# Expert batches: every class rounded up to 128 rows instead of 256, in 36 tiles a pass for 39

### Which function is being tuned?

```
x = x + 0.5 * ffn(layernorm(x))
x = x + attn(layernorm(x))
x = x + 0.5 * ffn(layernorm(x))

def ffn(x):                       # 8 experts, 128 -> 512 -> 128
    h = mod(int32(x[:, 0] + x[:, 1]), 8)        # the class of a row
    for e in 0..7:
        w = 0.5 if e in (h, (h + 1) % 8) else 0
        y += w * (relu(x @ W1[e] + b1[e]) @ W2[e] + b2[e])
```

### What was edited?

Each class is cut into tiles of 256 rows as far as whole ones go, and the rest of it into blocks of 128, rounded up. The number of whole tiles is fixed at PURE = 32 - 7 = 25 (there are at least so many; those beyond are treated as blocks). The 71 - 50 = 21 blocks left make ten tiles of two blocks, each block with experts of its own, and one tile of a single block: 36 tiles a pass. `layout` sets the order: three pure tiles, then two pure ones and a mixed one in turn, and last the single block. The tables are stored by block, `tile.at` says where a tile's entries lie, and PE's and VectorE's `load` take twice as many numbers in every tile. In a mixed tile, layer 1 runs block by block with matmuls of 128 columns, and layer 2 takes its weights by block. The sort gains the steps that tell whole tiles from the rest. The diff below is cut to what the prediction speaks of.

```diff
-    NJ = N // FT + E - 1
-    NB = NJ * SUB
+    NB = N // P + E - 1
+    NJ = (NB + SUB - 1) // SUB
+    LAST = NB - (NJ - 1) * SUB
+    PURE = N // FT - (E - 1)
+    MIXED = NJ - PURE
...
+        def layout(j):
+
+            m = max(0, j - (NJ - 3 * MIXED) + 1) // 3
+            is_pure = j < NJ - 3 * MIXED or (j - (NJ - 3 * MIXED)) % 3 < 2
+            return (j - m, True) if is_pure else (PURE + m - 1, False)
...
-                load, held = table(PE_E, tab_w[:].rearrange("p j e -> p (j e)"), 2, (E - 1) * WS), {}
+                load, held = table(PE_E, tab_w[:].rearrange("p j e -> p (j e)"), 2 * SUB, (E - 1) * WS), {}
...
-                    for c in range(CH):
-                        hi = w1v[:, bass.ds(held[tile.j][e] + c * P, P)]
-                        lo = w1v[:, bass.ds(held[tile.j][e] + DFF + c * P, P)]
-                        o = H[e][:, c, :]
-                        nc.tensor.matmul(o, hi, xhi[tile.k][:], start=True, stop=False)
-                        nc.tensor.matmul(o, hi, xlo[tile.k][:], start=False, stop=False)
-                        ins = nc.tensor.matmul(o, lo, xhi[tile.k][:], start=False, stop=True)
+                    for s in range(1 if tile.pure else tile.subs):
+                        at, tok = held[tile.j][2 * s + e], slice(0, FT) if tile.pure else slice(s * P, (s + 1) * P)
+                        for c in range(CH):
+                            hi = w1v[:, bass.ds(at + c * P, P)]
+                            lo = w1v[:, bass.ds(at + DFF + c * P, P)]
+                            o = H[e][:, c, tok]
+                            nc.tensor.matmul(o, hi, xhi[tile.k][:, tok], start=True, stop=False)
+                            nc.tensor.matmul(o, hi, xlo[tile.k][:, tok], start=False, stop=False)
+                            ins = nc.tensor.matmul(o, lo, xhi[tile.k][:, tok], start=False, stop=True)
...
                     for c in range(CH):
-                        w = w2v[:, bass.ds(held[tile.j][e] + c * 2 * P, 2 * P)]
-                        wh = w2v[:, bass.ds(held[tile.j][e] + c * 2 * P, P)]
-                        for s in range(SUB):
-                            tok = slice(s * P, (s + 1) * P)
+                        for s in range(tile.subs):
+                            at, tok = held[tile.j][e if tile.pure else 2 * s + e], slice(s * P, (s + 1) * P)
+                            w = w2v[:, bass.ds(at + c * 2 * P, 2 * P)]
+                            wh = w2v[:, bass.ds(at + c * 2 * P, P)]
...
-                link(v.tensor_scalar(n8_i[:], n8[:], float(FT - 1), None, ALU.add))
-                link(v.tensor_scalar(n8_i[:], n8_i[:], 8, 8, ALU.arith_shift_right, ALU.arith_shift_left))
+                link(v.tensor_copy(n8_i[:], n8[:]))
+                link(v.tensor_scalar(n8_i[:], n8_i[:], 8, None, ALU.arith_shift_right))
+                link(v.tensor_copy(p8[:], n8_i[:]))
+                link(v.tensor_tensor_scan(whole[:, 1:E + 1], ones_row[:, 0:E], p8[:], 0.0, ALU.mult, ALU.add))
+                link(v.tensor_scalar(whole[:, 1:E + 1], whole[:, 1:E + 1], float(PURE), None, ALU.min))
+                link(v.tensor_tensor(p8[:], whole[:, 1:E + 1], whole[:, 0:E], ALU.subtract))
+                v.scalar_tensor_tensor(out=from8[:], in0=p8[:], scalar=float(FT), in1=t8[:, 0:E], op0=ALU.mult, op1=ALU.add)
+                v.scalar_tensor_tensor(out=sh8[:], in0=whole[:, 0:E], scalar=float(FT), in1=t8[:, 0:E], op0=ALU.mult,
+                                       op1=ALU.subtract)
+                link(v.scalar_tensor_tensor(out=n8[:], in0=p8[:], scalar=-float(FT), in1=n8[:], op0=ALU.mult, op1=ALU.add))
+                v.tensor_tensor(later[:], posv[:], each(from8[:]), ALU.is_ge)
+                link(v.tensor_scalar(n8_i[:], n8[:], float(P - 1), None, ALU.add))
+                link(v.tensor_scalar(n8_i[:], n8_i[:], 7, None, ALU.arith_shift_right))
                 link(v.tensor_copy(n8[:], n8_i[:]))
-                link(v.tensor_tensor_scan(pc[:, 1:E + 1], ones_row[:, 0:E], n8[:], 0.0, ALU.mult, ALU.add))
-                link(v.tensor_tensor(sh8[:], pc[:, 0:E], t8[:, 0:E], ALU.subtract))
-                link(v.tensor_tensor(posv[:], posv[:], sh8[:].rearrange("p (e a) -> p e a", a=1).to_broadcast([P, E, NT]),
-                                     ALU.add))
+                v.tensor_scalar(move8[:], whole[:, 1:E + 1], -float(FT), float(PURE * FT), ALU.mult, ALU.add)
+                link(v.tensor_tensor_scan(parts[:, 1:E + 1], ones_row[:, 0:E], n8[:], 0.0, ALU.mult, ALU.add))
+                link(v.scalar_tensor_tensor(out=move8[:], in0=parts[:, 0:E], scalar=float(P), in1=move8[:], op0=ALU.mult,
+                                            op1=ALU.add))
+                v.tensor_tensor(posv[:], posv[:], each(sh8[:]), ALU.add)
+                link(v.tensor_tensor(later[:], later[:], each(move8[:]), ALU.mult))
+                link(v.tensor_tensor(posv[:], posv[:], later[:], ALU.add))
...
-                load = table(DVE_E, tab_b2[:], 1, (E - 1) * D)
+                load = table(DVE_E, tab_b2[:], SUB, (E - 1) * D)
```

More of the change, by code:

```diff
@@ L256, in of_slot @@
         def of_slot(k):
-            return (NJ - k + SLOTS - 1) // SLOTS
+            return sum(SUB if j < NJ - 1 else LAST for j in range(k, NJ, SLOTS))
+        def layout(j):
+            m = max(0, j - (NJ - 3 * MIXED) + 1) // 3
+            is_pure = j < NJ - 3 * MIXED or (j - (NJ - 3 * MIXED)) % 3 < 2
+            return (j - m, True) if is_pure else (PURE + m - 1, False)
+        assert sorted(layout(j)[0] for j in range(NJ)) == list(range(NJ)) and layout(NJ - 1) == (NJ - 1, False)
         class Tile:
@@ L265, in __init__ @@
                 self.k, self.slot = j % 2, j % SLOTS
+                self.subs = SUB if j < NJ - 1 else LAST
+                self.cols = self.subs * P
+                self.at, self.pure = layout(j) if 0 <= j < NJ else (j, True)
             def __add__(self, n):
@@ L473, in _ @@
                 for m in range(AHEAD):
-                    gather(Tile(r, m), places[:, m, :])
+                    gather(Tile(r, m))
                 pool.wait_ge(back_ready, 1 + r)
                 for j in range(NJ + BEHIND):
-                    tile, idx = Tile(r, j), places[:, j + AHEAD, :]
+                    tile = Tile(r, j)
                     if j + AHEAD < NJ:
@@ L756, in step @@
                             pe.wait_ge(xlo_ready, tile.done())
-                        for s in range(SUB):
+                        for s in range((tile + 1).subs):
                             ins = nc.tensor.transpose(XTP[:, s * P:(s + 1) * P], xn[(tile + 1).k][:, s, :], ident[:])
@@ L991, in residual @@
                         dve.wait_ge(scat[tile.slot], (tile + -SLOTS).moved())
-                    for s in range(SUB):
-                        ins = v.tensor_tensor(O[tile.slot][:, s, :], G[tile.slot][:, s, 0:D], b2e, ALU.add)
+                    for s in range(tile.subs):
+                        ins = v.tensor_tensor(O[tile.slot][:, s, :], G[tile.slot][:, s, 0:D],
+                                              b2v[:, bass.ds(at[0 if tile.pure else s], D)], ALU.add)
                     ins.then_inc(res_done, 1)
                 def collect(tile):
-                    o = O[tile.slot][:]
+                    o, y = O[tile.slot][:, 0:tile.subs, :], Y[tile.k][:, 0:tile.subs, :]
                     dve.wait_ge(y_ready, tile.done())
-                    v.scalar_tensor_tensor(out=o, in0=Y[tile.k][:, :, 0:P], scalar=scl[:, 2:3], in1=o, op0=ALU.mult,
+                    v.scalar_tensor_tensor(out=o, in0=y[:, :, 0:P], scalar=scl[:, 2:3], in1=o, op0=ALU.mult,
                                            op1=ALU.add).then_inc(y_half, 1)
                     dve.wait_ge(y_half, tile.done())
-                    v.scalar_tensor_tensor(out=o, in0=Y[tile.k][:, :, P:2 * P], scalar=scl[:, 2:3], in1=o,
+                    v.scalar_tensor_tensor(out=o, in0=y[:, :, P:2 * P], scalar=scl[:, 2:3], in1=o,
                                            op0=ALU.mult, op1=ALU.add).then_inc(o_ready, 1)
```

94 lines of the change are left out of this document (59 added, 35 removed).

### What did one profiled run look like?

The page is one execution under the profiler, slowest core; times in us unless marked ns, Lnnn a source line. Parts: engine busy times, 40 slices in busy tenths (PEclk is TensorE's granted clock), DMA queues, the critical chain, the costliest instruction groups (busy, mean ns, idle before and its releaser), DMA issues.

```text
span 634.1 us, 15601 instructions
## 1 busy us (share of the span) xinstructions
PE 560.7 (88%) x5193; PEld 470.6 (74%) x5193; DVE 450.9 (71%) x1022; ACT 316.7 (50%) x526; POOL 351.0 (55%) x436
## 2 busy tenths in 40 slices
PE   0289899999999999984799838999999999999994
PEld 0146699999999999971466626589999999999993
DVE  6894677777777777764876769377777777777773
ACT  2355555555555555520987400165555555555551
POOL 2043757777777677451006610437776777777635
PEclk9997999999999999995999969799999999999998
DMA  9997111111212212107303360111111111221200
GB/s 244 324 204 98 44 37 51 52 47 53 48 48 52 41 36 48 27 29 187 80 1 68 68 135 1 29 32 47 53 48 47 52 54 48 50 51 43 34 19 13
DMA packets 46426, 41.89 MB, mean 66 GB/s; under 512 B 6485, under 2 KB 39595, under 8 KB 46354
## 3 DMA queue, kind: packets, MB, share of 16 engines
q1 hardware_dynamic: 35378, 21.65, 15.4%
q0 software_dynamic: 9984, 18.81, 12.1%
q10 hardware_dynamic: 992, 0.44, 0.4%
HBM read 23.93 MB, written 18.74 MB: 67 GB/s over the span
## 4 chain that ended last, share of the span: by engine, by line
PE 75%; DVE 9%; issue 4%; ACT 3%; DMA 3%; POOL 3%; SPq 2%; POOLq 0%; DVEq 0%
PE ps L740 20%; PE ps L722 11%; PE ps L724 10%; PE ps L723 10%; PE ps L742 10%; PE ps L704 3%; PE ps L758 3%; PE ps L654 2%; SPq L343 2%; DMA X<-in_L_attn_x 1%; DVE X L1055 1%; DVE bn L1034 1%; PE ps L664 1%; POOL G L458 1%; PE ps L804 1%
## 5 line engine op out<-in xcount | busy, mean ns | idle before, releaser
L984 DVE SCALAR_TENSOR_TENSOR hlo<-ps,hhi 128x1024 f16<-128x1024 f32 x156 | 190.9, 1225 | 108.8 <-ACT hhi L563 108.8
L563 ACT ACTIVATE hhi<-ps 128x1024 f16<-128x1024 f32 x156 | 159.4, 1023 | 183.0 <-PE ps L724 183.0
L740 PE MATMUL ps<-w2s,hhi 128*128 x1248 | 222.1, 273 | 0.0
L742 PE MATMUL ps<-w2s,hlo 128*128 x1248 | 214.1, 219 | 0.0
L458 POOL DMA_INDIRECT G<-rows,places x156 | 155.5, 997 | 101.7 <-issue 49.4
L722 PE MATMUL ps<-xhi,w1s 128*128 128x256 f16 x624 | 170.3, 273 | 2.6 <-DVE xlo L979 2.1
L723 PE MATMUL ps<-xlo,w1s 128*128 128x256 f16 x624 | 170.2, 273 | 0.0
L724 PE MATMUL ps<-xhi,w1s 128*128 128x256 f16 x624 | 170.2, 273 | 0.0
L740 PEld LDWEIGHTS ps<-w2s,hhi 128*128 128x128 f16 x1248 | 121.8, 98 | 13.7
L742 PEld LDWEIGHTS ps<-w2s,hlo 128*128 128x128 f16 x1248 | 122.1, 98 | 1.7
L465 POOL DMA_INDIRECT out<-O,places x78 | 78.4, 1005 | 43.0 <-issue 33.2
(11 more groups left out here) (216 smaller groups left out, 517.6 us busy)
## 6 DMA issues: line engine op xcount, KB each, us to landing
rows<-X SPq DMA_DIRECT2D x2, 2080.0 KB, 22.9
rows<-X SPq DMA_DIRECT2D x4, 1040.0 KB, 7.4
X<-in_L_attn_x SPq DMA_DIRECT2D x8, 512.0 KB, 8.0
X<-x1d SPq DMA_DIRECT2D x8, 512.0 KB, 7.2
G<-rows,places POOLq DMA_INDIRECT x156, 2.6
w1r<-in_L_ffn_W SPq DMA_DIRECT2D x1, 2048.0 KB, 11.4
x1d<-O,places POOLq DMA_INDIRECT x78, 2.3
out<-O,places POOLq DMA_INDIRECT x78, 2.3
```

The costliest lines, as they stand in the source:

```text
L563: nc.scalar.activation(hhi[tile.k][e][:], H[e], ACT.Relu).then_inc(hi_done[e], 1)
L740: nc.tensor.matmul(Y[tile.k][:, s, :], hhi[tile.k][e][:, c, tok], w, start=first, stop=False, skip_group_check=True)
L742: ins = nc.tensor.matmul(Y[tile.k][:, s, 0:P], hlo[tile.k][e][:, c, tok], wh, start=False, stop=(e == 1 and c == CH - 1), skip_group_check ...
L984: v.scalar_tensor_tensor(out=hlo[tile.k][e][:], in0=H[e], scalar=0.0, in1=hhi[tile.k][e][:], op0=ALU.max, op1=ALU.subtract).then_inc(lo_do ...
```

### How long did it take before?

| what | us |
|---|---|
| median of three runs | 633.6 |
| the profiled execution | 635.86 |
| its span, first to last instruction | 634.1 |
| PE busy | 560.7 (88%) |
| VectorE busy | 450.9 (71%) |
| GpSimd busy | 351.0 (55%) |
| ScalarE busy | 316.7 (50%) |

### What happened to the run time?

Faster: a run takes 3.8% less time than it did.

| | before | after |
|---|---|---|
| median of four runs | 633.89 us | 609.43 us (609.14 to 610.69) |
| ratio, 95% interval | | 0.9621 [0.9607, 0.9635] |
| the profiled execution | 635.86 | 610.69 |
| its span | 634.1 | 609.0 |

The change makes the kernel 24.5 us faster; the forecast was 14.5. Layer 1 now has the lines L747 to L749 (L722 to L724 before), layer 2 L765 and L767, the load of table values L302, the one-hot matmuls L727, the last one-hot tile L984, the warm-ups L677 and the scatter L487.

What follows compares the result with a forecast made beforehand. The PE array was taken to bound the passes, tile after tile, with its sequencer's lead close behind. Fewer tiles -38.3, stalls +16.4, sorts +5.2 and +2.2 gave -14.5 us: 621.4 profiled, 619 median; range 603 to 634.

Steps and rivals of the forecast that it cites:

- the likeliest case: The forecast's own sum, 14.5 us faster, with its own range 611 to 626 us and chance 0.50.
- rival 1: PE's sequencer keeps up, its lead hiding the load of four or that load costing little more: 603 us, chance 0.20.
- the load of four numbers: PE's class-number load in every tile: 537 ns for two becomes 1.0 us for four, 0.47 more.
- The lower bound of that step: PE's load of four taking no longer than its load of two: 0 added, against 0.47 taken.
- The sequencer's account: PE's register instructions at 0.124 us outrun its 0.8 us lead: 0.8 a mixed tile, 16.4 us of stalls in all.
- some 17 matmuls: Cap set by PE's queue on how far the sequencer can run ahead, so lead stays at 0.8 us.
- Fewer tiles: Both expert passes, 78 blocks become 71: 17.85 us up to the last layer 1 plus one 1.28 scatter, 38.3 in both.
- The last tile: Single-block tile ending each pass: eight register instructions a half, 0.99 against 0.66 us, costing 0.2 each.
- The sorts: VectorE's added operations make PE wait: 2.2 us in the first sort, 5.2 in the second.
- The clock's share: PE's lower granted clock around the sorts: 1.65 us added in the second (0 to 4), 0.5 in the first.
- rival 2: Short matmuls in a row in mixed tiles run 0.082 us apart, 1.32 more a tile: 630 us, chance 0.11.
- rival 3: Pure tiles' layer 2 works out addresses per block, 8 instructions for 4, 43 us in two passes: 646 us, chance 0.10.

Runs made afterwards that it cites:

- its experiment: The changed kernel with layer 2 of pure tiles taking weights by block from registers of its own, eight register instructions a half for four: 624.88 us, 0.9839.
- its two variants: The kernel before with PE's load reading four numbers where it read two, 634.32 us; the kernel before with the sort's added work alone, 641.4 us.
- again: The changed kernel itself, run again on the same chip as the shifted-table run: 611.1 us, 0.9631.
- its five variants with as many: Changed kernel with two loads of two (625.17 us), per-block layer-2 addresses (624.88), short tile in the middle (610.52), no mixed tiles (612.38), table 8 bytes later (630.35).

### Why was the prediction right or wrong, point by point?

**Direction and range: right; the likeliest case: wrong.** What came is rival 1, the sequencer keeps up, at 5.8 us above its price: on the profiled time 610.7 for 604.9. That case had a chance of 0.20. That the forecast of 14.5 lies no further off is in part luck: the 5.2 us at the end, which no term of the sum had, took that much back; without them 29.7 would have been gained, twice the forecast.

**The step that failed** is *the load of four numbers*: "from one value to two, 304 to 537 ns; so four are 537 + 2 x 233 = 1.0 us, in every tile". On it rested 16.4 us of stalls; the changed kernel loses 1.3 in its mixed tiles (ten of 0.06 to 0.07 a pass, the pace of the short matmuls) and 0.5 to the sequencer in the two last tiles. The slope itself was exact: from a start off 16 bytes four values take 1.001 us. But entries stored by block put each tile's four values at a multiple of 16 bytes from the table's start, and from there they take 0.33, about what one takes. The lower bound of that step (nothing added) was too high; a gain of 0.2 lay below it. The load was the only edit of the sequencer's work that came in every tile, and it turned from 0.47 more to 0.21 less. This is shown from both sides: the kernel before gets both durations in neighbouring tiles, and moving the table by eight bytes brings back the forecast's 1.0 us and its stalls. The Trainium skill (Runtime: NRT & Kernel Launch, Instruction fetch mechanics) has about 200 ns a register even in bulk, said there of register loads that the runtime puts in; the unaligned load of four agrees with that growth (233 a value), the aligned one at 332 ns does not, and the measurement decides.

**The sequencer's account** was right in kind. Its register counts (16 and 8 in mixed tiles, 8 and 4 in pure ones), its pace of 0.124 and the stall after layer 2 are in the trace of the shifted table. That the lead ends at some 17 matmuls holds too: counted by starts, no register instruction of either kernel was issued further ahead of its matmul. The size was a sixth short: 19.3 us above the changed kernel, which has 0.5 of the sequencer's itself, so 19.8 for 16.4. With the load at 1.0 us the account let two pure tiles win the whole lead back; the third window of that run shows 5.62 for 5.48, a loss of 0.14 where it had none.

**Fewer tiles**: 17.85 + 1.28 a pass forecast. From the fifth tile to the last scatter 17.6 a pass were gained; with the 0.6 of the mixed tiles and the 1.0 of the last tile put back, 19.2.

**The last tile**, 0.2 a pass forecast for the sequencer: 1.0. Of it 0.27 is the sequencer (0.88 from the first start to the last of twelve instead of 0.61), and 0.73 was missed: the first half of its layer 1 lasts 0.66 instead of 1.31 and no longer covers VectorE's split of the tile before, for which the second half waits. The change halves the cover, not only the work. With the short tile in the middle it is gone.

**The sorts**, 2.2 + 5.2 = 7.4 forecast, 3.1 + 4.25 = 7.3 in the trace. So close an agreement is luck: the first was 0.9 short and the second 0.95 over, and the experiment that adds them alone gives 6.6 by the medians and 8.8 by its trace. The one-hot tile came 3.46 us later after the second rank matmuls (3.55 forecast) and PE's gap became 5.01 (5.1). The clock's share was split wrongly: 1.67 was lost in the one-hot part, as forecast, but the long warm-up then took 0.8 less, which the forecast did not have. The granted clock stood at 0.50 (1.2 GHz) from 376 to 383, after PE had waited 5.01 us; in the kernel before, after 1.59 us of waiting, it was 1.00 in that part and 0.50 only where the long warm-up ran. So here the one-hot part ran at the lower level, and less of the long warm-up did (0.60 from 387.76 to 392).

**Short matmuls** (rival 2): 0.056 each, no slowing to the 0.082 of that rival. The Trainium skill (TensorE: Matmul & The Clock Gate, Back-to-back issue gap) gives about 81 ns; the 24 in a row here, each with a weight load of its own, don't agree.

**Pure tiles with addresses per block** (rival 3): the counts rule it out, and its experiment shows what it would have cost, 12 us in the passes (15 in time), not 43, since the load was short.

**Nothing forecast for the end**: the sum had no term for it. It is +5.2 us after the last scatter, the largest single miss after the load. Between the last scatter's issue and the end of GpSimd's drain lie

| indirect DMAs in the run | us |
|---|---|
| 312, of them 156 gathers (before, and its two variants) | 4.0 |
| 312, of them 170 gathers (28 spare ones) | 5.15 |
| 304, of them 162 gathers (20 spare ones) | 5.15 |
| 288 (last tile moves two blocks) | 9.56 |
| 284 (after, again, and its five variants with as many) | 9.23 |

It goes with what was issued earlier, not with the last scatter, which lands in 2 us. It is not the count alone (4.0 and 5.15 at 312), and 20 spare gathers gave the same 5.15 as 28. What GpSimd does in that time, no run here shows; the cause stays open.

**Nothing forecast for the attention stage**: right. The 1.8 us of the stage table are the two levels of that stage, which the kernel before shows by itself.

### What carries over to other kernels?

A small operation is priced by its own form: size and start address together, not by a line through two neighbours; where the sequencer feeds the array, keep the values of one step in four words at a 16-byte boundary. Keep an account of the sequencer's lead beside the busy times, since 0.7 us of load in a tile was worth 19 us of the whole and no busy time shows it. Where a change shortens a step, ask what that step covered (the last tile here), and look at what lies behind the last instruction.

### What did the runs show of the hardware?

- Loads of table values on PE's sequencer: two 0.537 us at every start, four 0.332 from a multiple of 16 bytes (counted from the table's start) and 1.001 from 8 bytes beside one. One value (on VectorE's) 0.304, two there 0.529.
- Gathers of one and the same row by 128 places: GpSimd waited 15.3 and 10.9 us for batches of 12. For a batch of 12 of distinct rows (but for padding), at the place of the 15.3, it waited 5.6; a gather of the kernel's own lands in 2.6 (median).
- The drain of GpSimd at the program's end ran 4.0 to 9.6 us past the last scatter's issue, the short ends where 304 or 312 indirect DMAs came before, the long where 284 or 288 did.
